# A graph layer on one core: in each phase TensorE does the spread products ahead of the look-ups

## The chip, the cores and the metric

The kernel runs on one core of a Trainium2 chip. The metric is the device time of one execution in microseconds. The engines are TensorE (PE; its weight loads are PEld), VectorE (DVE), ScalarE (ACT), GpSimd (POOL) and SyncE (SP). Each works down a list of its own, and they meet at semaphores only.

## The reference, cut to what matters

6,250 nodes have 128 features each; there are 206,250 directed edges, sorted by the node at which they end, each with 64 attributes. `h` is the rectified layer norm of `x`.

```python
deg = jnp.maximum(jnp.zeros((n,), x.dtype).at[dst].add(1.0), 1.0)
edge_weight = (deg[src] * deg[dst]) ** (-0.5)
edge_msg = jax.nn.relu(edge_attr @ W1e + b1e) @ W2e + b2e
messages = (h[src] + edge_msg) * edge_weight[:, None]
agg = jax.ops.segment_sum(messages, dst, num_segments=n)
combined = (1.0 + gin_eps) * h + agg
out = jax.nn.relu(combined @ W1n + b1n) @ W2n + b2n + h
out = out * jax.lax.rsqrt(jnp.mean(out * out, axis=-1, keepdims=True) + RMS_EPS) * rms_w
return x + out
```

The expensive part is the sum over the edges: for each edge a small network over its attributes, the row of its source node and a scale that depends on both ends. The document is about that part alone.

## The kernel before, in words

The kernel prepares the nodes (norm, degrees, tables), walks once over all edges (`edge_pass`), and then runs the network over the nodes. The edges come in 1,612 tiles of 128, and the edge pass takes them in S = 48 steps of up to 34 tiles. All engines run the same loop over steps, from -1 to 49, each with its own list; PE's list for one step is `one(c, u)` in `pass_tensor`.

Of a step's tiles 18 are "dense" and 16 "gathered". For a gathered tile GpSimd fetches the source rows from memory, one indirect DMA a tile (line 1051). For a dense tile nothing is fetched. The rows of the sources are summed by a matrix of counts instead, which says how often each of the 6,250 nodes occurs as a source in each narrow window of end nodes. It is made and used in this way:

- DVE compares the edges' numbers with constants (the codes: `pair`, lines 1275 and 1278), PE multiplies two such comparisons for two tiles at a time (`count_pair`, line 1127; pairs 0 to 8 of a step), and ScalarE copies the counts out of PSUM into a strip (`keep_counts`, line 1221). There is one bank pair for the counts, so the product of a pair waits for the copy of the pair before it, and for its own codes.
- One step later PE multiplies the strip with the table of node rows: 49 products of 126 x 256 that add up in one bank (`spread_rows`, line 1138). These are the spread products. They are dealt out over the five phases: `SPREAD_AT` gives 8, 2, 14, 14 and 11.
- When all 49 are done, DVE takes the sums out of that bank (`keep_x`, lines 1339 and 1341), which also frees it. The first spread product of the next step waits for that: the semaphore `x_ready`, waited for in `spread_rows` where `k0 == 0`.

The scale of each dense edge's source is looked up in a similar way. DVE makes a comparison (`turn_low`, line 1263), PE multiplies it with a small table (`look`, line 1092: 8 products in a phase, 4 in the last), and DVE picks the right column of the result (`pick_s`, line 1291: 4 picks in a phase, 2 in the last). This is done for the step after the one whose edges are worked on.

A step has five phases, `p` 0 to 4. In each, PE first does the edge network's products (`edge_mlp`, lines 1071 and 1077); then in phase 1 the sums of the gathered tiles of the step before (`sum_gathered`, line 1117), in phase 4 the sums of the dense tiles (`sum_dense`, line 1105); then the product of the odd pair 2p+1 (not in phase 4); then the look-up, the phase's share of the spread products, and the few products that carry sums into the windows of the result: `window_gathered` and `window_dense` in phase 0 (lines 1157 to 1164), `turn` in phase 4 (lines 1150 and 1151); and at the end the product of the even pair 2p+2, or of pair 0 of the next step.

DVE's list in a phase matters as well (`one` in `pass_vector`). In phase 0 it begins with `keep_x` of two steps before. In each phase it then makes the codes of pair 2p+2, the next comparison for a look-up, other work of the phase (scalings, line 1306 and 1319; additions into the result, lines 1331 and 1333), then the picks of the phase's look-up, and behind these the codes of pair 2p+3. In the last phase the order is: codes of pair 0 of the next step, comparison, two picks, codes of pair 1 of the next step, two scalings of gathered tiles; and right behind these comes the next step's phase 0 with `keep_x`:

```python
if live(c - 2) and p == 0:
    keep_x(c - 2)
```

The order of all lists is written out by hand in these functions; no planner sets it.

Of the kernel before, what the change touches and what calls it, by code (L numbers as in the profile page):

```python
# [903 lines left out]
def live(c):  # L904

    return not isinstance(c, int) or 0 <= c < S
# [44 lines left out]
def edge_pass(nc, t, loop, table, s_kp, low_src, T16, acc, rel_s, rel_d, lo_h, iota_l, hi_f, code, s_parts, off, base_f, base_i,  # L951
# [8 lines left out]
    with ExitStack() as st:  # L960
# [100 lines left out]
        def pass_tensor(pe):  # L1061
            def edge_mlp(c, u, p):

                if p in ATTR_PHASES:
                    pe.wait_ge(attr_in[u][ATTR_PHASES.index(p)], (c - u) * 8 + 16)
                if not (isinstance(c, int) and c * U + PHASES[p][0] < 1):
                    pe.wait_ge(r_ready, c * U + PHASES[p][0])
                pairs = pairs_of(p)
                for odd in range(2):
                    rowsof = slice(odd * ED, odd * ED + ED)  # L1070
                    nc.tensor.matmul(z_bank[:, odd * 512:odd * 512 + len(pairs) * D], ones_bf[rowsof, :],  # L1071
                                     bias_split[rowsof, 0, 0:len(pairs) * D], start=True, stop=False)
                for j, pair in enumerate(pairs):
                    for odd in range(2):
                        rowsof = slice(odd * ED, odd * ED + ED)
                        at = odd * 512 + j * D
                        mm = nc.tensor.matmul(z_bank[:, at:at + D], attr[rowsof, u, pair, :], w1e[rowsof, :],  # L1077
                                              start=False, stop=j == len(pairs) - 1)
                mm.then_inc(z_ps, 1)

            def look(c, p):

                first, last = LOOKS[p], LOOKS[p + 1]
                pe.wait_ge(low_t_ready, c * NPH + (p + 1))
                if not (isinstance(c, int) and c * UL + first < 1):
                    pe.wait_ge(s_ready, c * UL + first)
                for k in range(first, last):
                    for j in range(2):
                        nth = 2 * (k - first) + j
                        at = nth * NBLK  # L1090
                        for part in range(2):
                            mm = nc.tensor.matmul(look_ps[:, at:at + NBLK], low_t[:, (c * NPH + p) % RL, nth * 128:(nth + 1) * 128],  # L1092
                                                  s_parts[:, part * NBLK:(part + 1) * NBLK], start=part == 0, stop=part == 1)
                mm.then_inc(looked, 1)

            def sum_dense(c, k):

                pe.wait_ge(sel_d_ready, c * UD + (k + 1))
                pe.wait_ge(r_ready, c * U + (k + 1))
                if k == 0 and not (isinstance(c, int) and c < 1):  # L1100
                    pe.wait_ge(sum_d_ready, c)
                    pe.wait_ge(sum_g_ready, c)
                first, n = UNITS_D[k]
                for g in range(n):
                    mm = nc.tensor.matmul(sum_d_ps[g * GW:(g + 1) * GW, :], sel_d[:, first + g, :], r_d[:, first + g, :],
                                          start=k == 0, stop=k == UD - 1 - g // 2, tile_position=(0, g * GW))
                mm.then_inc(summed_d, 1)

            def sum_gathered(c, u, i):

                pe.wait_ge(sel_g_ready, c * UG + (i + 1))
                pe.wait_ge(r_ready, c * U + (UD + i + 1))
                if i == 0:
                    pe.wait_ge(sum_d_ready, c + 1)
                first, n = UNITS_G[i]
                for g in range(n):
                    mm = nc.tensor.matmul(sum_g_ps[g * GW:(g + 1) * GW, :], sel_g[:, first + g, :], edge_rows[:, u, first + g, 1:XW],  # L1117
                                          start=i == 0, stop=i == UG - 1, tile_position=(0, g * GW))
                mm.then_inc(summed_g, 1)

            def count_pair(c, u, p):

                pe.wait_ge(pair_ready, c * NA + (p + 1))
                if not (isinstance(c, int) and c * NA + p < 1):
                    pe.wait_ge(strip_ready, c * NA + p)
                for j in range(2):
                    mm = nc.tensor.matmul(pair_bank[:, j * 512:j * 512 + CW], low_oh[:, (u + 2 * p // LB) % 2, :, 2 * p % LB + j], code_oh[:, p % PB, j, :, 0:W],  # L1127
                                          start=True, stop=True)
                mm.then_inc(pair_ps, 1)

            def spread_rows(c, u, k0, k1):

                if k0 == 0:
                    pe.wait_ge(strip_ready, c * NA + NA)
                    if not (isinstance(c, int) and c < 1):
                        pe.wait_ge(x_ready, c * 2)
                for k in range(k0, k1):
                    mm = nc.tensor.matmul(x_sum[0:XC, 0:2 * D], strip[:, u, k, :], T16[:, k, :],  # L1138
                                          start=k == 0, stop=k == NBLK - 1)
                if k1 == NBLK:  # L1140
                    mm.then_inc(x_ps, 1)

            def turn(c):

                pe.wait_ge(sum_d_ready, c + 1)
                pe.wait_ge(sum_g_ready, c + 1)
                pe.wait_ge(place_ready, c * 2 + 2)
                if not (isinstance(c, int) and c < 1):
                    pe.wait_ge(added, c * 2)
                nc.tensor.matmul(turned_bank[:, 0:WIN], sum_d, place[:, 1, :], start=True, stop=True)  # L1150
                nc.tensor.matmul(turned_bank[:, WIN:2 * WIN], sum_g[:, D:2 * D], place[:, 2, :], start=True,
                                 stop=True).then_inc(turned_ps, 1)

            def window_gathered(c):

                pe.wait_ge(turned_ready, c + 1)
                nc.tensor.matmul(win_g, w2e[:, :], turned[:, WIN:2 * WIN], start=True, stop=False)
                nc.tensor.matmul(win_g, sum_g[:, 0:D], place[:, 2, :], start=False, stop=True).then_inc(win_g_ps, 1)

            def window_dense(c):  # L1160

                pe.wait_ge(x_ready, c * 2 + 2)
                nc.tensor.matmul(win_d, w2e[:, :], turned[:, 0:WIN], start=True, stop=False)
                nc.tensor.matmul(win_d, sum_x[0:XC, :], place[0:XC, 0, :], start=False, stop=True).then_inc(win_d_ps, 1)

            def one(c, u):
                for p in range(NPH):
                    last = p == NPH - 1
                    if live(c):
                        edge_mlp(c, u, p)  # L1170
                    if live(c - 1) and p == 1:
                        for i in range(UG):
                            sum_gathered(c - 1, 1 - u, i)
                    if live(c) and last:
                        for k in range(UD):
                            sum_dense(c, k)
                    if live(c) and not last:
                        count_pair(c, u, 2 * p + 1)
                    if live(c + 1):
                        look(c + 1, p)  # L1180
                    if c == S and p == 0:
                        spread_rows(c - 1, 1 - u, 0, NBLK)
                    elif c < S and live(c - 1) and SPREAD_AT[p] < SPREAD_AT[p + 1]:
                        spread_rows(c - 1, 1 - u, SPREAD_AT[p], SPREAD_AT[p + 1])
                    if live(c - 2) and p == 0:
                        window_gathered(c - 2)
                        window_dense(c - 2)
                    if live(c - 1) and last:
                        turn(c - 1)
                    if live(c) and not last:  # L1190
                        count_pair(c, u, 2 * p + 2)
                    if live(c + 1) and last:
                        count_pair(c + 1, 1 - u, 0)
            steps(pe, one)

        def pass_scalar(act):
# [281 lines left out]
```

## Time and profile before

| | before |
|---|---|
| median of 3 runs | 1157.91 us (1157.89 to 1157.98) |
| the profiled execution, its time and its span | 1157.82 us, 1155.9 us |
| PE busy | 1021.4 us, 88% of the span |
| DVE busy | 941.3 us, 81% |
| ACT busy | 713.7 us, 62% |
| POOL busy | 785.1 us, 68% |
| mean granted clock of TensorE | 0.994 |

The edge pass runs from about 98 us to about 1098 us of the span; what lies ahead prepares the nodes, what lies behind is the nodes' network. Two shares of busy time close to each other say little by themselves: which engine waits for which, and where in a step, is read from the waits and from the timeline. In a row of the timeline stand the start, the length to the end of the last instruction of the group, the engine, the line, the operation, and the number of instructions; in brackets the idle time of the engine ahead of it and what ended it. Matmuls overlap, so one group can begin before the length of the one ahead of it is over.

### The profile page before, as it was taken

The numbers are of one execution on the slowest core, as the hardware profiler recorded it, in microseconds if no ns is written. First come the engines' busy times: TensorE is split into PE (matmuls) and PEld (weight loads), VectorE is DVE, ScalarE is ACT, GpSimd is POOL, SyncE is SP. The second block draws the span as 40 slices with busy tenths as digits, with TensorE's granted clock in tenths as the row PEclk, the third lists the DMA queues.
The fourth block names the chain that finished last, engine by engine and source line by source line (L and its number), as shares of the span: only waits on it lengthen the run. The fifth ranks groups of instructions, "written<-read, shape, count | busy, mean of one in ns | idle before, by whom it ended". The sixth has DMA issues, their size and how long they took to land. (4 is left out here: it accounts for less than half of the span.)

```text
span 1155.9 us, 35720 instructions
## 1 busy us (share of the span) xinstructions
PE 1021.4 (88%) x12915; PEld 809.5 (70%) x12915; DVE 941.3 (81%) x4071; ACT 713.7 (62%) x1315; POOL 785.1 (68%) x790
## 2 busy tenths in 40 slices
PE   0515999999999999999999999999999999999986
PEld 0513777777777777777777777777777777777743
DVE  7998888788887888878878788788887888878658
ACT  8854666666666666666666666656666666666435
POOL 1045777777777777777777777677676776767364
PEclk9999999999999999999999999999999999999988
DMA  6045445454454454544545445444454444542463
GB/s 222 15 178 166 143 126 153 130 135 133 130 155 128 130 138 131 152 133 127 139 129 153 129 126 142 126 144 125 121 150 126 132 131 125 151 128 68 128 266 119
DMA packets 60620, 158.47 MB, mean 137 GB/s; under 512 B 16820, under 2 KB 24551, under 8 KB 60065
## 3 DMA queue, kind: packets, MB, share of 16 engines
q1 hardware_dynamic: 35504, 103.53, 26.8%
q0 software_dynamic: 23936, 49.45, 19.4%
q10 hardware_dynamic: 1008, 3.21, 0.8%
q8 instruction: 106, 1.74, 0.6%
q14 instruction: 66, 0.53, 0.1%
HBM read 149.43 MB, written 6.69 MB: 135 GB/s over the span
## 5 line engine op out<-in xcount | busy, mean ns | idle before, releaser
L1051 POOL DMA_INDIRECT arena<-node_rows,idx x748 | 742.0, 992 | 268.3 <-issue 194.5
L1221 ACT ACTIVATE arena<-bank 128x686 f16<-128x686 f32 x432 | 393.3, 910 | 351.7 <-PE bank L1127 351.7
L1291 DVE SCALAR_TENSOR_TENSOR arena<-iota_h,hi_f,bank 128x49 f32<-128x49 f32 x864 | 179.4, 262 | 168.4 <-PE bank L1092 155.8
L1278 DVE TENSOR_SCALAR arena<-iota_c,code 128x343 f16<-128x343 f16 x864 | 303.6, 425 | 0.1
L1138 PE MATMUL bank<-t_words,arena 128*126 128x256 f16 x2352 | 302.1, 276 | 0.4 <-DVE arena L1341 0.4
L1127 PE MATMUL bank<-arena 128*128 128x343 f16 x864 | 223.1, 340 | 43.7 <-ACT arena L1221 42.2
L1138 PEld LDWEIGHTS bank<-t_words,arena 128*126 128x126 f16 x2352 | 250.6, 136 | 1.1 <-issue 0.8
L1213 ACT ACTIVATE arena<-bank 128x512 f32<-128x512 f32 (+1 forms) x432 | 226.3, 570 | 33.9 <-PE bank L1077 32.0
L1077 PE MATMUL bank<-w1e,arena 64*128 64x128 f32 x3264 | 221.9, 272 | 0.0
L1077 PEld LDWEIGHTS bank<-w1e,arena 64*128 64x128 f32 x3264 | 217.9, 190 | 3.8
L1127 PEld LDWEIGHTS bank<-arena 128*128 128x128 f16 x864 | 83.4, 132 | 96.3 <-issue 81.1
L1092 PEld LDWEIGHTS bank<-s_parts,arena 128*128 128x128 f16 x1728 | 75.1, 97 | 60.0 <-DVE arena L1263 25.6
L1092 PE MATMUL bank<-s_parts,arena 128*128 128x49 f16 x1728 | 83.3, 185 | 29.4 <-DVE arena L1263 25.3
L1263 DVE TENSOR_SCALAR arena<-arena,part_f 128x516 f16<-128x516 f16 (+1 forms) x240 | 104.6, 436 | 0.6 <-DVE t_words L640 0.6
L1117 PE MATMUL bank<-arena 128*32 128x256 f32 x1536 | 92.8, 382 | 0.0
L1071 PE MATMUL bank<-bias_split,ones_bf 64*128 64x512 bf16 (+2 forms) x480 | 86.1, 355 | 0.0
L1275 DVE TENSOR_TENSOR arena<-lo_h,iota_l 128x768 f16<-128x768 f16 x144 | 79.3, 551 | 2.4 <-PE bank L1127 2.4
L1071 PEld LDWEIGHTS bank<-bias_split,ones_bf 64*128 64x128 bf16 x480 | 23.0, 93 | 71.9 <-issue 71.9
L1306 DVE TENSOR_TENSOR arena<-arena 128x128 f32<-128x128 f16 (+1 forms) x240 | 72.6, 351 | 0.0
L1291 DVE DVE_READ_ACCUMULATOR arena<-iota_h,hi_f,bank 128x1 f32 x864 | 71.1, 82 | 0.0
L1117 PEld LDWEIGHTS bank<-arena 128*32 128x32 f32 x1536 | 44.8, 109 | 30.7
L1319 DVE TENSOR_TENSOR arena<-arena 128x128 f32<-128x128 f16 x192 | 64.2, 376 | 0.1
(201 smaller groups left out, 875.5 us busy)
## 6 DMA issues: line engine op xcount, KB each, us to landing
arena<-low_src SPq DMA_DIRECT2D x50, 588.0 KB, 7.0
arena<-in_attr SPq DMA_DIRECT2D x48, 512.0 KB, 3.7
arena<-in_attr SPq DMA_DIRECT2D x48, 448.0 KB
arena<-node_rows,idx POOLq DMA_INDIRECT x748
arena<-in_attr SPq DMA_DIRECT2D x48, 128.0 KB
node_rows<-arena SPq DMA_DIRECT2D x1, 3160.5 KB, 8.9
arena<-in_x ACTq DMA_DIRECT2D x7, 448.0 KB, 11.4
arena<-in_x SPq DMA_DIRECT2D x6, 512.0 KB, 13.3
```

The lines of the kernel that those rows point to most:

```text
L1051: nc.gpsimd.indirect_dma_start(out=edge_rows[:, u, j, 0:ROW], out_offset=None, in_=table, in_offset=bass.IndirectOffsetOnAxis(ap=idx[:, c, ...
L1071: nc.tensor.matmul(z_bank[:, odd * 512:odd * 512 + len(pairs) * D], ones_bf[rowsof, :], bias_split[rowsof, 0, 0:len(pairs) * D], start=Tru ...
L1077: mm = nc.tensor.matmul(z_bank[:, at:at + D], attr[rowsof, u, pair, :], w1e[rowsof, :], start=False, stop=j == len(pairs) - 1)
L1092: mm = nc.tensor.matmul(look_ps[:, at:at + NBLK], low_t[:, (c * NPH + p) % RL, nth * 128:(nth + 1) * 128], s_parts[:, part * NBLK:(part + ...
L1117: mm = nc.tensor.matmul(sum_g_ps[g * GW:(g + 1) * GW, :], sel_g[:, first + g, :], edge_rows[:, u, first + g, 1:XW], start=i == 0, stop=i = ...
L1127: mm = nc.tensor.matmul(pair_bank[:, j * 512:j * 512 + CW], low_oh[:, (u + 2 * p // LB) % 2, :, 2 * p % LB + j], code_oh[:, p % PB, j, :, ...
L1138: mm = nc.tensor.matmul(x_sum[0:XC, 0:2 * D], strip[:, u, k, :], T16[:, k, :], start=k == 0, stop=k == NBLK - 1)
L1213: nc.scalar.activation(out.rearrange("p (j o) d -> p o j d", o=2), z[:, :, j0:j0 + n // 2, :], ACT.Relu).then_inc(r_ready, 1)
L1221: nc.scalar.activation(strip[:, u, :, 2 * p * W:2 * p * W + 2 * W].rearrange("p k (t w) -> p t k w", t=2), pair_bank[:, :].rearrange("p (t ...
L1263: nc.vector.tensor_scalar(low_t[:, (c * NPH + p) % RL, 0:LOW_ROWS * run].rearrange("p (a r) -> p a r", a=LOW_ROWS), low_b[:, u, LOW_AT[p]: ...
L1278: ins = nc.vector.tensor_scalar(code_oh[:, p % PB, j, :, 0:W], iota_c[:, :].rearrange("p (k w) -> p k w", w=W), code[:, column(c), 2 * p + ...
L1291: ins = nc.vector.scalar_tensor_tensor(out=loop.picked[:, at:at + NBLK], in0=iota_h[:, :], scalar=hi_f[:, column(c), at_slot], in1=look_ps ...
```

## The change

In PE's list the look-up of each phase moves behind the spread products, the window products (phase 0) and the turning products (phase 4), and stays ahead of the product that ends the phase. All other lists, all waits and all data are as before.

```diff
                     if live(c) and not last:
                         count_pair(c, u, 2 * p + 1)
-                    if live(c + 1):
-                        look(c + 1, p)
                     if c == S and p == 0:
                         spread_rows(c - 1, 1 - u, 0, NBLK)
                     elif c < S and live(c - 1) and SPREAD_AT[p] < SPREAD_AT[p + 1]:
                         spread_rows(c - 1, 1 - u, SPREAD_AT[p], SPREAD_AT[p + 1])
                     if live(c - 2) and p == 0:
                         window_gathered(c - 2)
                         window_dense(c - 2)
                     if live(c - 1) and last:
                         turn(c - 1)
+                    if live(c + 1):
+                        look(c + 1, p)
                     if live(c) and not last:
                         count_pair(c, u, 2 * p + 2)
```

## Rows read from the trace of the kernel before

**Rows 1.** Waits of PE, steady steps, 137 to 1070: us, times, longest.
```profile
PE bank L1127 <- ACT arena L1221: 34.5, 85, 0.6
```
**Rows 2.** Waits of DVE in the same stretch.
```profile
DVE arena L1291 <- PE bank L1092: 148.2, 98, 2.0
```
**Rows 3.** Windows, one step: length, busy by engine, PEclk, DMA share, GB/s.
```profile
614.61:635.38 20.77, 19.98 (x264) 15.93 (x265) 17.06 (x80) 12.99 (x21) 15.89 (x17) 1.00 0.49 137
```
**Rows 4.** Timeline of PE, phase 2, from the look-up into phase 3.
```profile
604.51 0.36 PE L1092 MATMUL bank<-s_parts,arena 128*128 128x49 f16 x8
604.72 1.72 PE L1138 MATMUL bank<-t_words,arena 128*126 128x256 f16 x14
606.27 0.50 PE L1127 MATMUL bank<-arena 128*128 128x343 f16 x2
606.70 0.39 PE L1071 MATMUL bank<-bias_split,ones_bf 64*128 64x512 bf16 x2
```
**Rows 5.** Timeline of PE, from phase 4's look-up to phase 0's spread products.
```profile
612.38 0.28 PE L1092 MATMUL bank<-s_parts,arena 128*128 128x49 f16 x4
612.50 1.39 PE L1138 MATMUL bank<-t_words,arena 128*126 128x256 f16 x11
...
614.17 0.50 PE L1127 MATMUL bank<-arena 128*128 128x343 f16 x2
614.61 0.39 PE L1071 MATMUL bank<-bias_split,ones_bf 64*128 64x512 bf16 x2
...
615.82 0.54 PE L1127 MATMUL bank<-arena 128*128 128x343 f16 x2
616.20 0.36 PE L1092 MATMUL bank<-s_parts,arena 128*128 128x49 f16 x8
616.40 1.07 PE L1138 MATMUL bank<-t_words,arena 128*126 128x256 f16 x8
```
**Rows 6.** Timeline of DVE, from phase 4's picks to the reduction of keep_x.
```profile
612.70 0.27 DVE L1291 SCALAR_TENSOR_TENSOR arena<-iota_h,hi_f,bank 128x49 f32<-128x49 f32 x1 [1.32 <-PE bank L1092]
...
613.07 0.73 DVE L1278 TENSOR_SCALAR arena<-iota_c,code 128x343 f16<-128x343 f16 x2
...
614.52 0.41 DVE L1341 TENSOR_REDUCE arena<-bank 126x128 f32<-126x256 f32 x1
```
**Rows 7.** Timelines of DVE and of PE, the step behind the last tiles.
```profile
1091.28 0.42 DVE L1341 TENSOR_REDUCE arena<-bank 126x128 f32<-126x256 f32 x1
...
1091.84 5.53 PE L1138 MATMUL bank<-t_words,arena 128*126 128x256 f16 x49 [0.42 <-DVE arena L1341]
```
**Rows 8.** Timeline of DVE, phase 1: first of four picks, then two codes.
```profile
601.72 0.27 DVE L1291 SCALAR_TENSOR_TENSOR arena<-iota_h,hi_f,bank 128x49 f32<-128x49 f32 x1 [2.00 <-PE bank L1092]
...
602.47 0.73 DVE L1278 TENSOR_SCALAR arena<-iota_c,code 128x343 f16<-128x343 f16 x2
```
**Rows 9.** Timelines of DVE and of PE, the first step.
```profile
96.81 0.73 DVE L1278 TENSOR_SCALAR arena<-iota_c,code 128x343 f16<-128x343 f16 x2
...
97.59 0.78 PE L1127 MATMUL bank<-arena 128*128 128x343 f16 x2 [0.70 <-DVE arena L1278]
```
**Rows 10.** Timelines of ACT and of PE, phase 1.
```profile
601.51 0.90 ACT L1221 ACTIVATE arena<-bank 128x686 f16<-128x686 f32 x1 [1.24 <-PE bank L1127]
...
602.56 0.51 PE L1127 MATMUL bank<-arena 128*128 128x343 f16 x2 [0.63 <-ACT arena L1221]
```
**Rows 11.** Timeline of PE, phase 2 of step 47, which has no look-up.
```profile
1081.93 1.69 PE L1138 MATMUL bank<-t_words,arena 128*126 128x256 f16 x14
1083.45 0.50 PE L1127 MATMUL bank<-arena 128*128 128x343 f16 x2
```
**Rows 12.** Lines 1278 and 1051, 137 to 1070: shortest, median, longest, ns.
```profile
L1278 DVE TENSOR_SCALAR arena<-iota_c,code x809: 403/424/449, 137.2 to 1069.9; 128x343 f16<-128x343 f16 x162
L1051 POOL DMA_INDIRECT arena<-node_rows,idx x702: 938/944/1912, 136.8 to 1068.8; - x176
```
**Rows 13.** Groups by line, POOL, 137 to 1070: busy, mean ns, idle before.
```profile
L1051 POOL DMA_INDIRECT arena<-node_rows,idx x702 | 692.2, 986 | 241.1 <-issue 182.0 <-ACT arena L1221 35.2 <-PE bank L1127 18.0
```

## The prediction

> **What bounds the kernel now.** I began with the busy shares and the slices of the page: TensorE (PE) is busy in nine tenths or more of every slice of the edge pass, VectorE (DVE) in about eight tenths, and PE's granted clock stays high. Then I took the waits of the steady steps. In 933 us PE waits for hardly anything but ScalarE's copy of the counts, 34.5 us or 0.77 us in each of 45 steps [rows 1], whereas DVE waits 148.2 us for look-ups [rows 2]. So PE paces the steps, each 20.77 us long at a granted clock of 1.00, the level of 2.4 GHz [rows 3], and DVE has time to spare, which it spends waiting for a look-up. A swap inside PE's list removes no product. It can only pay by shortening a wait of PE or a seam between products, and it costs where something that hangs on a look-up comes too late for PE. What hangs on it is DVE's picking and everything that DVE has queued behind the picks, because DVE works strictly down its own list. I therefore followed, phase by phase, the timeline of PE and that of DVE over one step.
>
> **What moves.** In phases 0 to 4 the 8, 2, 14, 14 and 11 spread products, in phase 0 the four kinds of window product too, and in phase 4 the turning products, go ahead of the look-ups. The look-up comes later by the time of what passes it. In phase 2 that is 1.55 us (604.72 to 606.27) [rows 4]. In phase 4 it is 1.67 us: 612.50 to 614.17 [rows 5]. The passing products come earlier by one look-up, 0.21 us [rows 4] or 0.12 us in phase 4 [rows 5]. No DMA is issued by any of them. The product that ends the phase starts as before as far as PE's own work goes, since the sum of what stands ahead of it is the same.
>
> **Phase 4 into phase 0: a new wait.** The first spread product of phase 0 must wait until DVE has run keep_x, which empties the spread's bank of the step before. DVE's list has, behind phase 4's look-up: two picks, the codes of pair 1, two scalings, and then keep_x with its reduction. Let L be the start of phase 4's look-up.
> PE, changed order: 0.12 us for the look-up (612.38 to 612.50), 0.44 for the product of pair 0 (614.17 to 614.61), 1.21 for the edge products (614.61 to 615.82), 0.38 for the product of pair 1 (615.82 to 616.20) [rows 5]. PE would reach the spread at L + 2.15.
> DVE: the first pick begins 0.32 after the look-up's start (612.70 against 612.38), and the reduction ends 2.23 after the first pick began (614.52 + 0.41 = 614.93, against 612.70) [rows 5, 6]. It runs with no gap in that stretch, so nothing can be squeezed out. It ends at L + 2.55.
> What PE needs from there to start the spread has one instance in this trace: in the step behind the last tiles PE waits for just this reduction, which ends at 1091.28 + 0.42 = 1091.70, and the product begins at 1091.84, 0.14 later [rows 7]. So the spread starts at L + 2.69 and PE stands for 0.54 us. The lower bound for the passing of the semaphore is the 0.04 between the end of the look-up (612.38 + 0.28) and the first pick [rows 5, 6]: 0.44. I take 0.54, the row with the same two instructions. Before, the look-up ran 1.67 us earlier and keep_x was done long before the spread's start at 616.40: cover of 1.47 us [rows 5, 6], all of it used up and more. The wait holds back all that stands behind it on PE: the spread, the windows, phase 0's look-up and everything later in the step.
>
> **Phase 2 into phase 3: a smaller wait.** Phase 2's look-up comes 1.55 us later, and behind it DVE has four picks and then the codes of pair 7, which PE needs in phase 3. From the start M of that look-up, PE takes 0.21 (604.51 to 604.72), then 0.43 for the product of pair 6 (606.27 to 606.70) [rows 4], and 1.21 for the edge products as above: M + 1.85. DVE begins to pick at M + 0.36 + 0.04, needs 0.75 for the four picks (601.72 to 602.47) and 0.73 for two codes [rows 8]: M + 1.88. The product of a pair began 0.05 after its codes where the trace shows it waiting for them (96.81 + 0.73 = 97.54, then 97.59) [rows 9], which makes a stall of 0.08; with the 0.14 of the other row it would be 0.17. If DVE gains a little, it is nothing. I take 0.08, from the row with the same instructions.
>
> **Where nothing comes late.** In phase 0 the picks now follow the look-up and not the scalings, but pair 3, which hangs on them, is needed only behind the edge products and the gathered sums of phase 1, over 1 us later. In phase 1 only two spread products pass, and PE waits there for ScalarE anyway (0.63 us) [rows 10]. Pair 5 comes 0.6 us ahead of its product. In phase 3 DVE has no codes to make for the next phase's first product, and pair 0 of the next step is ready 1.5 us ahead. The count copies of ScalarE follow the products and keep their distances; the gathers wait for products and copies and move with them.
>
> **A seam.** 14 spread products behind a look-up take 1.55 us [rows 4], and behind a product of a pair 1.52 (1081.93 to 1083.45, in the step where no look-up is left) [rows 11]. I count 0.03 saved in phases 0 and 2, together 0.06. In phase 1 ScalarE's wait swallows it, in phase 3 its copy ends only just before it is needed, and in phase 4 the trace shows no gain. Look-ups behind a spread, a window or a turning product are not in the trace; from 0.05 saved to 0.05 lost on each of two such seams a step is the bound that I allow, because 0.03 is the largest difference that the rows of one seam show; I count nothing.
>
> **The sum.** 0.54 + 0.08 - 0.06 = 0.56 us in a step. The new wait needs a look-up in phase 4 of the step before and a keep_x: steps 2 to 47, 46 of them; the wait in phase 3 has steps 1 to 46, also 46. In steps 0 and 47 the swapped kinds don't stand together, and nothing changes. 46 x 0.56 = 25.8 us. The profiled execution took 1157.82 us (its span is 1155.9, some 2 us lie around it), 0.09 under the median of the runs shown. So 1157.8 + 25.8 = 1184 us.
> Low end of the forecast: 0.44 + 0 - 0.12 (every phase but one gains the seam) = 0.32 a step, 14.7 us, 1172.5. High end: 0.54 + 0.17 + 0.10 for the seams = 0.81 a step, 37 us, 1195.
>
> **Rivals.**
> *Hidden by ScalarE's wait (no change).* PE stands 0.63 us in phase 1 for the copy of the counts. If that copy were late by ScalarE's own backlog, the 0.54 lost ahead of it would be taken out of the 0.63, and a step would lengthen by 0.08 - 0.06 = 0.02: 1158.7 us. Against it: ScalarE stood idle for 1.24 us before that copy, until the product ended [rows 10]. The wait moves along with the product. Chance 0.05.
> *No wait, and the seams are won (faster).* Its place is the first spread product of phase 0. It decides there whether the reduction ends before L + 2.15 less the passing of the semaphore. Should keep_x not be the last thing that it waits for, with the picks and codes 0.5 us shorter, then 0.03 is saved in two or three phases: 46 x 0.06 = 2.8 us, 1155 us. For it: PE's own work is not longer anywhere. Against: DVE's stretch has no gap, and its operations hardly vary (the codes 403 to 449 ns) [rows 12]. Chance 0.05.
> *The gathers set the pace (slower still).* GpSimd's gathers mostly take 0.944 us, but up to 1.912 [rows 12], with 0.30 between two. 702 in 45 steps are 15.6 a step; at a mean of 0.986, from the costliest groups of that stretch [rows 13], they need 20.06 of 20.77 us. DVE's work is pressed into fewer and longer runs. With two more long gathers a step (2 x 0.97) GpSimd needs 22.0, 1.23 more than a step now: 1157.8 + 46 x 1.23 = 1214 us. Against: DVE has long runs now too, and the slack is 0.71 + 0.56 before it decides. Chance 0.06.
> *Codes that wait for gathers (much slower).* Suppose that a comparison of DVE must wait until a running gather ends. Then the chain from the look-up to keep_x is longer by up to one gather, 0.94 us, because the codes of pair 1 lie in it: 0.56 + 0.94 = 1.50 a step, 69 us, 1227. The rows speak against it: 809 codes, run while GpSimd was gathering most of the time, took at most 449 ns [rows 12]. Chance 0.04.
> The Trainium skill ("SBUF — State Buffer", section "SBUF: two separate sides") has such a rule: VectorE in a two-port mode and GpSimd take an exclusive lock on a shared port pair, and whichever comes second is blocked for the whole instruction. For VectorE as the loser this trace does not agree, as no code was ever stretched by a gather; for GpSimd as the loser the gathers of 1.9 us are at least no contradiction.
>
> **How the numbers follow.** The forecast has 0.80, mostly between 1172 and 1195; the rivals 0.05, 0.05, 0.06 and 0.04. I set the range at 1169 to 1198, a little beyond the two bounds for the seams that the trace doesn't show; the two slow rivals and the two without a loss lie outside. A difference under 0.2%, 2.3 us, can't be told from no change. Slower has 0.80 + 0.06 + 0.04 = 0.90, the same 0.05, faster 0.05.
>
> **What would show it.** In the changed profile's waits, PE's line for spread products should have a wait for keep_x's reduction (it has one in the whole span now), some 46 times at 0.4 to 0.6 us, 20 to 25 us in all; the pair products a small wait for codes, about 46 times at 0.05 to 0.2; ScalarE's 0.77 a step should stay. A step should be 21.3 us long. Wrong it would be if the spread shows no such wait, if ScalarE's waits shrink by as much, or if gathers or codes are stretched.

## The result, and the profile after

The changed kernel takes 1187.37 us (1186.45 to 1188.46, 8 runs) against 1158.66 us (1157.89 to 1159.63, 8 runs): 28.7 us longer, a ratio of 1.0248 with a 95% interval of 1.0237 to 1.0259. The forecast was 1184 us, 25.8 us above the kernel before. The profiled execution took 1187.92 us, its span is 1186.2 us.

PE's waits in the steady steps of the changed kernel, 137 to 1098 us (total, times, longest), with ScalarE's copy of the counts, which was the only wait before [rows 1], and a new one:

```profile
PE bank L1127 <- ACT arena L1221: 35.5, 81, 0.7
PE bank L1138 <- DVE arena L1341: 17.4, 45, 0.4
```

The first spread product of a step (line 1138) now waits for keep_x's reduction (line 1341), 45 times in 45 steps. One step of the changed kernel, as windows (length, busy time of PE, PEld, DVE, ACT and POOL, granted clock, DMA share, GB/s), against [rows 3]:

```profile
609.29:630.67 21.38, 20.18 (x263) 16.09 (x263) 17.13 (x82) 12.97 (x21) 15.49 (x16) 1.00 0.49 133
```

The step is 0.61 us longer, the busy times are much the same, and the granted clock is the same. The timeline shows where the 0.61 went. PE, from phase 4's look-up to the windows of phase 0, the answer to [rows 5]:

```profile
608.74 0.26 PE L1092 MATMUL bank<-s_parts,arena 128*128 128x49 f16 x4
608.84 0.52 PE L1127 MATMUL bank<-arena 128*128 128x343 f16 x2
609.29 0.39 PE L1071 MATMUL bank<-bias_split,ones_bf 64*128 64x512 bf16 x2
...
610.50 0.54 PE L1127 MATMUL bank<-arena 128*128 128x343 f16 x2
611.43 1.06 PE L1138 MATMUL bank<-t_words,arena 128*126 128x256 f16 x8 [0.38 <-DVE arena L1341]
612.32 0.39 PE L1157 MATMUL bank<-arena,w2e 128*128 128x128 f32 x2
...
613.22 0.37 PE L1092 MATMUL bank<-s_parts,arena 128*128 128x49 f16 x8
613.42 0.52 PE L1127 MATMUL bank<-arena 128*128 128x343 f16 x2
613.87 0.39 PE L1071 MATMUL bank<-bias_split,ones_bf 64*128 64x512 bf16 x2
```

and DVE over the same time, the answer to [rows 6]:

```profile
609.04 0.27 DVE L1291 SCALAR_TENSOR_TENSOR arena<-iota_h,hi_f,bank 128x49 f32<-128x49 f32 x1 [1.49 <-PE bank L1092]
...
609.41 0.74 DVE L1278 TENSOR_SCALAR arena<-iota_c,code 128x343 f16<-128x343 f16 x2
610.03 0.66 DVE L1319 TENSOR_TENSOR arena<-arena 128x128 f32<-128x128 f16 x2
610.61 0.34 DVE L1339 TENSOR_SCALAR arena<-iota,off,x_scale 128x128 f32<-128x128 f32 x1
610.86 0.42 DVE L1341 TENSOR_REDUCE arena<-bank 126x128 f32<-126x256 f32 x1
```

Read the two together. DVE stands idle until the look-up ends at 609.00, begins to pick at 609.04, and works without a gap until the reduction ends at 610.86 + 0.42 = 611.28. PE's product of pair 1 starts at 610.50; the product behind it would start 0.38 later, as in [rows 5], at 610.88. It starts at 611.43, 0.15 after the reduction's end. PE has lost 0.55 us. The row puts only 0.38 down as idle, because the end of the product ahead is modelled at 610.50 + 0.54: the starts of products are the sounder measure.

The smaller wait, phase 2 into phase 3, in PE's timeline shortly before, the answer to [rows 4]:

```profile
600.66 0.36 PE L1092 MATMUL bank<-s_parts,arena 128*128 128x49 f16 x8
600.87 0.52 PE L1127 MATMUL bank<-arena 128*128 128x343 f16 x2
601.32 0.39 PE L1071 MATMUL bank<-bias_split,ones_bf 64*128 64x512 bf16 x2
...
602.61 0.54 PE L1127 MATMUL bank<-arena 128*128 128x343 f16 x2
```

and in DVE's timeline, the answer to [rows 8]:

```profile
601.07 0.27 DVE L1291 SCALAR_TENSOR_TENSOR arena<-iota_h,hi_f,bank 128x49 f32<-128x49 f32 x1 [0.35 <-PE bank L1092]
...
601.81 1.34 DVE L1278 TENSOR_SCALAR arena<-iota_c,code 128x343 f16<-128x343 f16 x4
```

From the edge products to the product of pair 7 it takes 602.61 - 601.32 = 1.29 us (1.28 in the next step) where the same stretch takes 1.21 elsewhere. The first two of the four codes are pair 7's; they end about 601.81 + 0.73 = 602.54, 0.07 ahead of the product. That 0.07 a step is in no list of waits, as it is shorter than the modelled tail of the edge products.

### The profile page after: what moved, and what is told of

It is laid out like the page before. It is cut to its first block and busy times, and to the rows that moved or that the text cites. A ratio compares the mean times of both kernels' runs of the same rounds, so it can differ in the third digit from the quotient of the medians.

```text
span 1186.2 us, 35720 instructions
## 1 busy us (share of the span) xinstructions
PE 1032.2 (87%) x12915; PEld 818.1 (69%) x12915; DVE 943.8 (80%) x4071; ACT 713.8 (60%) x1315; POOL 774.9 (65%) x790
## 5 line engine op out<-in xcount | busy, mean ns | idle before, releaser
L1051 POOL DMA_INDIRECT arena<-node_rows,idx x748 | 731.8, 978 | 308.2 <-issue 196.5
L1138 PE MATMUL bank<-t_words,arena 128*126 128x256 f16 x2352 | 298.3, 274 | 18.2 <-DVE arena L1341 18.2
L1138 PEld LDWEIGHTS bank<-t_words,arena 128*126 128x126 f16 x2352 | 261.6, 136 | 53.2 <-issue 43.1
L1127 PE MATMUL bank<-arena 128*128 128x343 f16 x864 | 226.8, 344 | 45.0 <-ACT arena L1221 42.4
L1127 PEld LDWEIGHTS bank<-arena 128*128 128x128 f16 x864 | 75.0, 136 | 91.9 <-issue 75.8
L1092 PEld LDWEIGHTS bank<-s_parts,arena 128*128 128x128 f16 x1728 | 79.3, 97 | 33.7 <-DVE arena L1263 25.6
```

The lines of the kernel that those rows point to most:

```text
L1051: nc.gpsimd.indirect_dma_start(out=edge_rows[:, u, j, 0:ROW], out_offset=None, in_=table, in_offset=bass.IndirectOffsetOnAxis(ap=idx[:, c, ...
```

## The experiments

All times below are medians beside the kernel before on the same chip: 1159.0 us for phase 4 put back, phase 4 alone, the scalings and the new deal in the old order, 1158.9 us for the other four. In some kernels two lines more stand in PE's list, so the reduction is line 1343 there instead of 1341.

**Phase 4's look-up put back, the other four swapped.**

```diff
+                    if live(c + 1) and p not in (0, 1, 2, 3):
+                        look(c + 1, p)
                     if c == S and p == 0:
...
-                    if live(c + 1):
+                    if live(c + 1) and p in (0, 1, 2, 3):
                         look(c + 1, p)
```

> The changed kernel, with phase 4's look-up put back ahead of its spread and turning products; the other four phases stay swapped. Theory (the wait for keep_x in phase 0 comes from phase 4's late look-up alone): PE's waits for the reduction fall from 47 to about 1, ScalarE's stay, and what is left is the 0.07 us in phase 3: 46 x 0.07 = 3 us above the kernel before, 1160 to 1164 us. Rival (late look-ups press VectorE's list in every phase, and the loss is the sum of that): a fifth of the loss goes, about 1181 us.

Measured: 1159.7 us, ratio 1.0011 (1.0002 to 1.0020), 1.3 us by the ratio, just under the range expected. The reduction is waited for once in the whole span, behind the last tiles, as in the kernel before:

```profile
PE bank L1138 <- DVE arena L1343: 0.4, 1, 0.4
```

So nearly the whole loss needs phase 4's late look-up. The four other swaps by themselves cost hardly more than can be told from nothing.

**Phase 4's look-up alone.** As above, with `p not in (4,)` and `p in (4,)`.

> The kernel before, with only phase 4's look-up put behind its spread and turning products. Theory: the whole wait for keep_x is there, 46 x 0.54 = 25 us: 1181 to 1186 us, with 46 or 47 waits for the reduction. Rival (the loss is spread over the phases): about 1164 us.

Measured: 1175.2 us, ratio 1.0141 (1.0125 to 1.0156): 16 us, neither my 25 nor the rival's 5. PE's waits, 140 to 1060:

```profile
PE bank L1138 <- DVE arena L1343: 7.9, 43, 0.2
```

The timelines of DVE and of PE in one step:

```profile
603.98 0.41 DVE L1343 TENSOR_REDUCE arena<-bank 126x128 f32<-126x256 f32 x1
...
603.61 0.54 PE L1127 MATMUL bank<-arena 128*128 128x343 f16 x2
603.99 0.36 PE L1092 MATMUL bank<-s_parts,arena 128*128 128x49 f16 x8
604.54 1.06 PE L1138 MATMUL bank<-t_words,arena 128*126 128x256 f16 x8 [0.19 <-DVE arena L1343]
```

The wait is there, but shorter. Here phase 0's look-up still stands between the product of pair 1 and the spread. It does 0.20 us of work while PE would wait, so the spread would start at 603.99 + 0.20 = 604.19 and starts at 604.54: 0.35 us. 46 x 0.35 = 16 us, what was measured. My expectation had taken the 0.54 over from the full change, where that look-up is gone from this place. That reading has a test:

**The look-ups of phases 0 and 4.** As above, with `p not in (0, 4)` and `p in (0, 4)`.

> The kernel before, with the look-ups of phases 0 and 4 moved as in the change, and those of phases 1 to 3 left. Moving phase 4's alone cost 16 us, the whole change 29. Theory (the look-up of phase 0, where it stays ahead, fills 0.21 us of TensorE's wait for the reduction; moved behind, it leaves the whole 0.54): 46 x 0.54 = 25 us, with up to 46 x 0.04 = 2 for seams: 1183 to 1187 us. Rival (the missing 12 us belong to the look-ups of phases 1 to 3, late on VectorE): 1173 to 1177 us as with phase 4 alone.

Measured: 1186.1 us, ratio 1.0232 (1.0218 to 1.0246), 27 us. PE's waits, 140 to 1060:

```profile
PE bank L1138 <- DVE arena L1343: 17.0, 44, 0.4
```

The missing 11 us are phase 0's. The cover that its look-up had given is 46 x 0.20 = 9 us of them; the rest is no more than the intervals allow. Phase 0's swap costs this only together with phase 4's: phases 0 to 3 together cost 1.3 us, phase 4 alone 16, phases 0 and 4 together 27.

**Phase 2's look-up alone.** As above, with `p not in (2,)` and `p in (2,)`.

> The kernel before, with only phase 2's look-up moved behind its 14 spread products. Theory (pair 7's codes come 0.07 us late in phase 3, and 0.03 less is spent on the seam): a step 0.04 to 0.07 us longer, 46 x that is 2 to 3 us: 1160 to 1163 us, the interval clear of one. Rival (the seams take back or give more than the wait): 1156 to 1159.5 us.

Measured: 1160.8 us, ratio 1.0018 (1.0009 to 1.0027), 2.1 us. The steps show 1.28 instead of 1.21 us ahead of the product of pair 7. The difference is small, but its interval excludes one. It is also about all that lies between phases 0 and 4 (27) and the full change (29).

**VectorE's scalings behind keep_x.** The changed kernel, and in VectorE's list:

```diff
                     if live(c - 2) and p == 0:
                         keep_x(c - 2)
+                    if live(c - 1) and p == 0:
+                        scale_gathered(c - 1, 1 - u, 0)
+                        scale_gathered(c - 1, 1 - u, 1)
...
-                    if live(c) and last:
-                        scale_gathered(c, u, 0)
-                        scale_gathered(c, u, 1)
```

> The changed kernel, with VectorE's two scalings of gathered tiles (0.57 us) moved from ahead of keep_x to right behind it. Theory: the chain from phase 4's look-up to the reduction is 0.57 us shorter, it ends at L + 1.98, passes at L + 2.12, and TensorE reaches the spread at L + 2.15: the wait goes, 1160 to 1165 us are left with the 0.07 us of phase 3. If the spread's wait is not for this chain but for something else that is late (strip, bank, clock), the time stays at 1187 us.

Measured: 1163.0 us, ratio 1.0034 (1.0022 to 1.0046), 4 us. PE's order is that of the change, every look-up is late, and yet 25 of the 29 us are gone. The timelines of DVE and PE in one step:

```profile
618.55 0.41 DVE L1341 TENSOR_REDUCE arena<-bank 126x128 f32<-126x256 f32 x1
...
618.77 0.54 PE L1127 MATMUL bank<-arena 128*128 128x343 f16 x2
619.15 1.03 PE L1138 MATMUL bank<-t_words,arena 128*126 128x256 f16 x8
```

The reduction ends at 618.96, and the spread starts at 619.15, the usual 0.38 behind the start of the product ahead. 0.19 us is left, of which some 0.15 passes before PE can see it. What the chain from look-up to reduction holds decides, to within a few hundredths of a microsecond.

**keep_x ahead of phase 4's picks.** The changed kernel, and in VectorE's list:

```diff
-                    if live(c - 2) and p == 0:
-                        keep_x(c - 2)
...
+                    if live(c - 1) and last:
+                        keep_x(c - 1)
                     if live(c + 1):
                         for k in range(LOOKS[p], LOOKS[p + 1]):
                             pick_s(c + 1, 1 - u, k)
```

> The changed kernel, with VectorE's keep_x moved ahead of phase 4's two picks, to where VectorE stands idle for that look-up. Theory: the reduction then hangs on the spread products of phase 4 and not on the look-up, it is done more than 1 us ahead of the next spread, and the wait goes: 1160 to 1165 us, as with the scalings behind keep_x. If any late look-up costs by itself: 1187 us.

Measured: 1160.9 us, ratio 1.0023 (1.0014 to 1.0033), 2.7 us by the ratio. PE's only wait in the steady steps, 140 to 1060, and one step in the timelines of DVE and of PE:

```profile
PE bank L1127 <- ACT arena L1221: 35.3, 83, 0.7
...
615.57 0.42 DVE L1341 TENSOR_REDUCE arena<-bank 126x128 f32<-126x256 f32 x1
...
617.70 1.03 PE L1138 MATMUL bank<-t_words,arena 128*126 128x256 f16 x8
```

The reduction now follows phase 4's spread products, in time that DVE had idle; it ends 1.71 us ahead of the spread, and no spread waits for it. This is the other end of the same chain, and the loss goes again. What stays is about what phase 2's swap costs.

**Another deal of the spread products, the order as before.** While reading the waits I saw that PE stands 0.63 us in phase 1 [rows 10], where only two spread products are done. The deal can be changed by one line:

```diff
-SPREAD_AT = [0, 8, 10, 24, 38, 49]
+SPREAD_AT = [0, 8, 16, 30, 44, 49]
```

> The kernel before, its order of look-up and spread unchanged, but the spread products dealt out 8, 8, 14, 14, 5 over the phases, not 8, 2, 14, 14, 11: six of them move from phase 4 into phase 1, where TensorE stands 0.63 us for ScalarE's copy. Theory (that wait is idle time which a product can fill, as the copy hangs on the product ahead): a step is about 0.6 us shorter, 46 x 0.6 = 28 us, 1129 to 1136 us. Rival (the gathers, 20.06 us a step, stop it first, or the wait moves along to another pair): 1140 to 1158 us.

Measured: 1140.9 us, ratio 0.9845 (0.9830 to 0.9860), 18 us faster than the kernel before. That beats both kernels, but 10 us of the expected 28 are missing. POOL's group of gathers, 140 to 1060 (busy, mean ns, idle time ahead and what ended it), and its waits by what ended them (total, times, longest):

```profile
L1051 POOL DMA_INDIRECT arena<-node_rows,idx x702 | 707.1, 1007 | 214.1 <-issue 162.9 <-PE bank L1127 30.2 <-ACT arena L1221 15.5
...
POOL arena L1051 <- issue: 162.9, 534, 0.3
POOL arena L1051 <- PE bank L1127: 30.2, 99, 0.3
POOL arena L1051 <- ACT arena L1221: 15.5, 51, 0.3
POOL arena L1051 <- PE bank L1117: 5.5, 18, 0.3
```

DVE's waits in the same stretch, the one that is new:

```profile
DVE arena L1319 <- DMA arena<-node_rows,idx: 59.9, 41, 3.1
```

PE's waits there:

```profile
PE bank L1127 <- DVE arena L1278: 10.3, 39, 0.6
PE bank L1127 <- ACT arena L1221: 3.2, 21, 0.2
```

ScalarE's wait is filled: 3.2 us instead of 34.5 [rows 1]. Now GpSimd paces the steps. The idle time ahead of a gather is 214.1 / 702 = 0.305 us on average and never more than about 0.3, whatever ended it: the 0.30 that the prediction read between two gathers, and nothing on top. In the kernel before it was 241.1 / 702 = 0.343 [rows 13], with single waits of up to 3.1 us. DVE's scalings wait 59.9 us for gathers to land, and the codes behind them in its list hold PE up. My expectation named this rival, with 1140 to 1158 us, and the time lies in its range; the theory had taken ScalarE's wait as the only limit.

**That deal together with the change's order.**

> The spread products dealt out 8, 8, 14, 14, 5 together with the change's order. With that deal and the old order TensorE waits for codes held up by gathers, at 1141 us. Theory (the wait for keep_x hangs on phase 4's look-up and not on how many products pass it): TensorE stands 0.54 us in phase 0 again; of that up to the 0.3 us a step goes that it lost to late gathers: 1150 to 1166 us. Rival (the gathers, not TensorE, set the pace there, and cover the whole wait): 1140 to 1144 us.

Measured: 1165.7 us, ratio 1.0060 (1.0047 to 1.0074) to the kernel before, 24.7 us above the new deal with the old order (on another chip). PE's waits, 140 to 1060:

```profile
PE bank L1138 <- DVE arena L1341: 16.9, 44, 0.4
PE bank L1127 <- DVE arena L1278: 12.9, 68, 0.2
```

Only 5 products and the turning ones pass phase 4's look-up here, not 11, and the wait is as long as before (0.38 to 0.39 by the rows in each kernel). So it is not the distance by which the look-up is put off that sets the wait. What counts is what stands on PE between the look-up and the spread, against what stands on DVE.

## Why the prediction was right, and where it was off

*What bounds the kernel.* PE paces the steps and DVE waits for look-ups, as read from [rows 1, 2]. This held: ScalarE's wait stayed at 35.5 us in 45 steps, 0.79 each against 0.77, and the added time is on PE.

*Phase 4 into phase 0.* Predicted 0.54 us, measured 0.55. The reduction's end came 2.24 us after the first pick's start (2.23 predicted) and the spread 0.15 after that (0.14). That phase 4's look-up is its source is shown by putting it back (28.7 us become 1.3); that keep_x behind it is the link is shown by the two kernels that keep the late look-up and shorten the chain (4 and 2.7 us).

*Phase 2 into phase 3.* Predicted 0.08, measured 0.07 to 0.08, and by itself 2.1 us.

*The seams.* This is the term that was mis-sized. I counted 0.06 us a step as saved. The pair products of phase 2, in the kernel before (the first, with 606.27 in [rows 4]) and in the changed one:

```profile
604.16 0.51 PE L1127 MATMUL bank<-arena 128*128 128x343 f16 x2 [0.15 <-ACT arena L1221]
...
620.17 0.51 PE L1127 MATMUL bank<-arena 128*128 128x343 f16 x2
622.25 0.52 PE L1127 MATMUL bank<-arena 128*128 128x343 f16 x2
```

The saving behind the products of a pair exists: they are 622.25 - 620.17 = 2.08 us apart, 0.03 less than before. But each seam has a second side, which I had left at nothing: from the product of a pair right behind a look-up to the next edge product it takes 0.45 us (613.42 to 613.87, 600.87 to 601.32), where behind a spread product it took 0.43 [rows 4]. Over the phases that eats the saving. 0.55 + 0.07 is 0.62 a step, and the changed step is 0.61 longer. The missing 0.06 x 46 = 2.8 us is the difference between the forecast of 25.8 and the measured 28.7.

*The sum.* 46 x 0.62 = 28.5 us. The profiled executions differ by 30.1. The rest of it lies at the start of the edge pass, where no spread product is due yet and PE's order is the same in both kernels. In the changed kernel's trace the products of a pair still take 0.78 us until 106 us, before they did from 97.59 to 100.5 only. That is 1.3 us, and the first product starts 0.4 later. The order is not the cause: with keep_x ahead, which has the change's order on PE, the products are short from 100.7 us on, and with phase 2's look-up alone they stay long until 106. The windows give a granted clock of 1.00, the level of 2.4 GHz, for this stretch in both kernels, but the clock records in the two traces begin only at 100.42 and at 106.81 us, just where the products become short. That TensorE ran at the lower level until then is likely; as there is no record for that time, it is not shown, nor why it lasted longer in one profiled execution than in the other.

*The rivals.* ScalarE's wait hid nothing. The gathers did not become slow: the longest took 1.489 us. The codes did not wait for gathers: 808 of them took 408 to 446 ns. The Trainium skill ("SBUF — State Buffer", section "SBUF: two separate sides") has VectorE in a two-port mode or GpSimd, whichever comes second, blocked for a whole instruction; for VectorE as the loser no run here shows it. No row tells whether the codes run in such a mode, so their even times, in which the prediction saw the trace disagree, do not speak against that rule. The gathers as pace-setters came true only where PE was made faster, in the new deal.

*The signs that I had named.* The spread waits 47 times for the reduction in the whole span, as foretold, but the list gives 18.2 us in all and not 20 to 25; the wait for codes is not listed at all. Both losses are there by the starts of products. I had worked out true losses and looked for them in a list that counts from modelled ends.

## What to carry to other kernels

When an instruction is moved back in one engine's list, follow the list of the engine that waits for it to its end, into the next iteration: here the loss was not in the picks, which had idle time ahead of them, but in a bank that was freed behind the codes and scalings that follow them. Two moves can cost more together than alone, when one of them takes away the work that filled the other's wait. And a wait that nothing else fills (0.63 us a step for a copy) is worth more attention than an order: filling it gained 18 us, until the next engine set the pace.

## What the runs showed of the hardware that was not expected

Where the list of waits gave 0.38 us for the new wait, the starts of products gave 0.55: the modelled tail of the product ahead (0.54 long, the next one 0.38 behind its start) hid about 0.16 us of the wait on TensorE, and the tail of the edge products hid a wait of 0.07 altogether. And GpSimd, busy 68% in the kernel before, was only some 3% from being the bound: by the prediction's count its gathers, one right behind another, need 20.06 us of a step of 20.77 [rows 13]. In the new deal, with 1.007 us a gather and 0.305 ahead of it, 748 gathers in 48 steps need 20.4 us a step by the same count, and 45 steps from 140.9 to 1056.7 us are 20.35 us each.
